# State-space scan: output product and odd input products on GpSimd, outputs summed by identity products on TensorE

### What is the reference?

```python
dt = soft_clamp(jax.nn.softplus(x @ Wdt.T + bdt), 0.001, 0.1, 0.5)
B_param = x @ WB.T
C_param = x @ WC.T
A = -jnp.exp(soft_clamp(A_log, -5.0, 5.0, 0.5))
dA = jnp.exp(soft_clamp(dt[..., None] * A[None, None], -8.0, 8.0, 0.5))
dB = dt[..., None] * B_param[:, :, None, :]
def step(h, inp):
    dAt, dBt, xt, Ct = inp
    h = dAt * h + dBt * xt[..., None]
    h_norm = jnp.sqrt(jnp.sum(h * h, axis=(1, 2), keepdims=True))
    scale = jnp.minimum(20.0 / (h_norm + 1e-08), 1.0)
    h = h * scale
    y = jnp.einsum('bdn,bn->bd', h, Ct) + Dp * xt
    return (h, y)
```

### What was edited?

VectorE keeps the scans and the input products of the even states. ScalarE copies B of every odd state and C of every state from PSUM to SBUF; from there GpSimd makes the input products of the odd states and all products with C. The sum over states is made by TensorE in PSUM banks 6 and 7, as a product of the identity with each f32 product tile, and ScalarE copies it to y once per sequence. On VectorE the input product of state n+1 stands ahead of the scan of the odd state n.

```diff
+        b_sb = k_words[:, 5120:6144]
+        c_sb = k_words[:, 3072:5120].rearrange("p (i t) -> p i t", i=2)
@@ pe_scan
+                    def sum_y(n):
+                        if n == 0:
+                            pe.wait_ge(y_added, b)
+                        pe.wait_ge(hc_done, N_ST * b + n + 1)
+                        for c in range(CPB):
+                            ins = pe.matmul(psum[:, 6 + c, :], ident[:, :], hc[:, n % 2, c * CH:(c + 1) * CH],
+                                            start=n == 0, stop=n == N_ST - 1)
+                        ins.then_inc(hc_used, 1)
                     for n in range(N_ST):
-                        pe.wait_ge(u_done, N_ST * b + n)
+                        pe.wait_ge(u_done, N_ST // 2 * b + (n + 1) // 2)
+                        pe.wait_ge(b_copied, N_ST // 2 * b + n // 2)
                         for c in range(CPB):
                             ins = pe.matmul(psum[:, c, :], sel[0:96, n, :], bc[0:96, ds(b * S + c * CH, CH)],
                                             start=True, stop=True)
                         ins.then_inc(bb_full, 1)
-                        pe.wait_ge(hc_done, N_ST * b + n)
+                        pe.wait_ge(c_copied, N_ST * b + n)
                         for c in range(CPB):
                             ins = pe.matmul(psum[:, 2 + c, :], sel[0:96, N_ST + n, :], bc[0:96, ds(b * S + c * CH, CH)],
                                             start=True, stop=True)
                         ins.then_inc(cb_full, 1)
+                        if n >= 2:
+                            sum_y(n - 2)
                         if n:
                             norm(n - 1)
+                    sum_y(N_ST - 2)
                     norm(N_ST - 1)
+                    sum_y(N_ST - 1)
@@ act_scan
                     for n in range(N_ST):
+                        if n % 2:
+                            act.wait_ge(bb_full, N_ST * b + n + 1)
+                            act.wait_ge(u_pool, N_ST // 2 * b + n // 2)
+                            act.activation(b_sb.rearrange("p (c t) -> p c t", c=CPB), psum[:, 0:2, :], ACT.Copy)\
+                               .then_inc(b_copied, 1)
                         act.wait_ge(scan_done, N_ST * b + max(n - 1, 0))
                         settled(act)
                         link(act.activation(d_a[:, n % 2, :], seq(dt, b), ACT.Tanh, scale=a16_f[:, n:n + 1]))
                         act.activation(d_a[:, n % 2, :], d_a[:, n % 2, :], ACT.Exp, scale=16.0).then_inc(da_ready, 1)
+                        act.wait_ge(cb_full, N_ST * b + n + 1)
+                        act.wait_ge(hc_done, N_ST * b + max(n - 1, 0))
+                        act.activation(c_sb[:, n % 2, :].rearrange("p (c t) -> p c t", c=CPB), psum[:, 2:4, :], ACT.Copy)\
+                           .then_inc(c_copied, 1)
                         if n:
                             squares(n - 1)
                     squares(N_ST - 1)
+                    act.wait_ge(hc_used, N_ST * (b + 1))
+                    act.activation(seq(y_t, b).rearrange("p (c t) -> p c t", c=CPB), psum[:, 6:8, :], ACT.Copy)\
+                       .then_inc(y_added, 1)
@@ dve_scan
+                def inputs(b, n):
+                    i = N_ST * b + n
+                    dve.wait_ge(bb_full, i + 1)
+                    if n >= 2:
+                        dve.wait_ge(scan_done, i - 1)
+                    dve.tensor_tensor(two(u_in[:, n % 2, :]), psum[:, 0:2, :], two(seq(dtx, b)), ALU.mult)\
+                       .then_inc(u_done, 1)
+
                 with dve.Fori(0, B) as b:
+                    inputs(b, 0)
                     for n in range(N_ST):
                         i = N_ST * b + n
-                        dve.wait_ge(bb_full, i + 1)
-                        dve.tensor_tensor(two(u_in[:, n % 2, :]), psum[:, 0:2, :], two(seq(dtx, b)), ALU.mult)\
-                           .then_inc(u_done, 1)
-                        dve.wait_ge(u_done, i + 1)
+                        if n % 2 and n + 1 < N_ST:
+                            inputs(b, n + 1)
+                        if n % 2:
+                            dve.wait_ge(u_pool, N_ST // 2 * b + n // 2 + 1)
+                        else:
+                            dve.wait_ge(u_done, N_ST // 2 * b + n // 2 + 1)
                         dve.wait_ge(da_ready, i + 1)
                         dve.wait_ge(sq_ready, N_ST * b + max(n - 1, 0))
+                        dve.wait_ge(hc_done, N_ST * b + max(n - 1, 0))
                         dve.tensor_tensor_scan(h_st[:, n % 2, :], d_a[:, n % 2, :], u_in[:, n % 2, :], 0.0,
                                                ALU.mult, ALU.add).then_inc(scan_done, 1)
-                        dve.wait_ge(scan_done, i + 1)
-                        dve.wait_ge(cb_full, i + 1)
-                        dve.wait_ge(y_added, N_ST * b + max(n - 1, 0))
-                        dve.tensor_tensor(two(hc[:, n % 2, :]), psum[:, 2:4, :], two(h_st[:, n % 2, :]), ALU.mult)\
-                           .then_inc(hc_done, 1)
@@ pool_scan
                     for n in range(N_ST):
-                        pool.wait_ge(hc_done, N_ST * b + n + 1)
+                        i = N_ST * b + n
+                        if n + 1 < N_ST and n % 2 == 0:
+                            pool.wait_ge(b_copied, N_ST // 2 * b + n // 2 + 1)
+                            pool.wait_ge(scan_done, N_ST * b + max(n, 0))
+                            settled(pool)
+                            pool.tensor_tensor(u_in[:, 1, :], b_sb, seq(dtx, b), ALU.mult).then_inc(u_pool, 1)
+                        pool.wait_ge(c_copied, i + 1)
+                        pool.wait_ge(scan_done, i + 1)
+                        pool.wait_ge(hc_used, N_ST * b + max(n - 1, 0))
                         settled(pool)
-                        if n == 0:
-                            ins = pool.tensor_copy(seq(y_t, b), hc[:, 0, :])
-                        else:
-                            pool.wait_ge(y_added, N_ST * b + n)
-                            settled(pool)
-                            ins = pool.tensor_tensor(seq(y_t, b), seq(y_t, b), hc[:, n % 2, :], ALU.add)
-                        ins.then_inc(y_added, 1)
+                        pool.tensor_tensor(hc[:, n % 2, :], c_sb[:, n % 2, :], h_st[:, n % 2, :], ALU.mult)\
+                            .then_inc(hc_done, 1)
```

More of the change, by code:

```diff
@@ L1028, in ssm @@
             sm = (var_ready, stats_ready, h_ready, ht_full, ht_ready)
[L1029 to L1032, removed]
+            (bb_full, cb_full, u_done, da_ready, scan_done, sq_ready, sq_used, c_copied, hc_done, hc_used, y_added, norm_read,
+             flag_ready, s_link, t_link, y_ready, yt_full, yt_read, b_copied, u_pool) = signals(
+                tag, "bb_full cb_full u_done da_ready scan_done sq_ready sq_used c_copied hc_done hc_used y_added "
+                "norm_read flag_ready s_link t_link y_ready yt_full yt_read b_copied u_pool")
             wdt, wbc, a_log = wq[:, 0, :], wk[:, 0, 0:2 * N_ST], wk[:, 1, 0:N_ST]
@@ L1177, in act_scan @@
                     squares(N_ST - 1)
+                    act.wait_ge(hc_used, N_ST * (b + 1))
+                    act.activation(seq(y_t, b).rearrange("p (c t) -> p c t", c=CPB), psum[:, 6:8, :], ACT.Copy)\
+                       .then_inc(y_added, 1)
             def dve_scan(dve):
+                two = lambda a: a.rearrange("p (c t) -> p c t", c=CPB)
+                def inputs(b, n):
[5 more added lines that the diff above has]
+                       .then_inc(u_done, 1)
@@ L1180, in dve_scan @@
                 dve.wait_ge(dt_done, 2 * B)
                 with dve.Fori(0, B) as b:
+                    inputs(b, 0)
                     for n in range(N_ST):
                         i = N_ST * b + n
-                        two = lambda a: a.rearrange("p (c t) -> p c t", c=CPB)
-                        dve.wait_ge(bb_full, i + 1)
-                        dve.tensor_tensor(two(u_in[:, n % 2, :]), psum[:, 0:2, :], two(seq(dtx, b)), ALU.mult)\
-                           .then_inc(u_done, 1)
@@ L1191, in dve_scan @@
                         dve.tensor_tensor_scan(h_st[:, n % 2, :], d_a[:, n % 2, :], u_in[:, n % 2, :], 0.0,
                                                ALU.mult, ALU.add).then_inc(scan_done, 1)
-                        dve.wait_ge(scan_done, i + 1)
-                        dve.wait_ge(cb_full, i + 1)
-                        dve.wait_ge(y_added, N_ST * b + max(n - 1, 0))
-                        dve.tensor_tensor(two(hc[:, n % 2, :]), psum[:, 2:4, :], two(h_st[:, n % 2, :]), ALU.mult)\
-                           .then_inc(hc_done, 1)
+                    dve.wait_ge(scan_done, N_ST * (b + 1))
@@ L1209, in pool_scan @@
                     for n in range(N_ST):
-                        pool.wait_ge(hc_done, N_ST * b + n + 1)
-                        settled(pool)
-                        if n == 0:
-                            ins = pool.tensor_copy(seq(y_t, b), hc[:, 0, :])
-                        else:
```

(11 more changed lines are left out.)

### Where does the old version spend its time?

The page is one execution under the profiler, slowest core; times in us unless marked ns, Lnnn a source line. Parts: engine busy times, 40 slices in busy tenths (PEclk is TensorE's granted clock), DMA queues, the critical chain, the costliest instruction groups (busy, mean ns, idle before and its releaser), DMA issues.

```text
span 3848.9 us, 54876 instructions
## 1 busy us (share of the span) xinstructions
PE 3139.2 (82%) x17528; PEld 1323.2 (34%) x17528; DVE 2664.3 (69%) x5187; ACT 1682.5 (44%) x2192; POOL 381.5 (10%) x327
## 2 busy tenths in 40 slices
PE   4599999899974444465999998999748999999996
PEld 1133444366641000121444343666521222222224
DVE  7677777255547999886777772555578887878843
ACT  1045555633215555310555555332101666666673
POOL 5100000000001333350000000000040000000001
PEclk8589999999986555575999998999865999999997
DMA  3300110000000000022010000000060011111000
GB/s 86 88 17 17 25 25 17 1 1 0 0 10 0 0 0 0 16 57 78 17 25 25 17 17 1 1 0 1 6 148 19 20 25 30 30 28 30 18 5 26
DMA packets 63563, 89.03 MB, mean 23 GB/s; under 512 B 11240, under 2 KB 38376, under 8 KB 62568
## 3 DMA queue, kind: packets, MB, share of 16 engines
q1 hardware_dynamic: 63320, 85.86, 9.0%
HBM read 59.87 MB, written 22.54 MB: 21 GB/s over the span
## 4 chain that ended last, share of the span: by engine, by line
PE 61%; DVE 22%; issue 9%; POOL 3%; ACT 2%; SPq 1%; DMA 1%; DVEq 0%; POOLq 0%; ACTq 0%
PE psum L394 15%; PE psum L461 13%; PE psum L732 11%; PE psum L488 9%; DVE q_stack L1191 6%; PE psum L721 6%; DVE m_max L526 5%; DVE m_max L528 4%; DVE q_stack L1186 2%; ACT e_t L619 2%; PE psum L397 1%; PE psum L492 1%; PE psum L202 1%; PE psum L427 1%; PE psum L903 1%
## 5 line engine op out<-in xcount | busy, mean ns | idle before, releaser
L619 ACT ACTIVATE e_t<-psum 128x1024 f32<-128x1024 f32 (+3 forms) x1280 | 1105.0, 897 | 711.6 <-PE psum L488 383.2
L394 PE MATMUL psum<-k_stack,q_stack 96*128 96x512 bf16 (+3 forms) x2560 | 883.3, 379 | 181.5 <-DMA k_stack<-k_dram 69.5
L526 DVE TENSOR_REDUCE m_max<-psum 128x1 f32<-128x512 f32 (+3 forms) x1536 | 792.7, 554 | 317.4 <-PE psum L394 173.5
L528 DVE TENSOR_REDUCE m_max<-psum 128x4 f32<-128x512 f32 x1024 | 650.0, 686 | 154.8 <-PE psum L394 147.6
L488 PE MATMUL psum<-q_stack,k_stack 120*128 120x512 bf16 (+4 forms) x2560 | 719.2, 352 | 32.3 <-issue 22.9
L461 PE MATMUL psum<-e_t,v_unit 128*9 128x512 f32 (+3 forms) x5120 | 594.0, 535 | 1.1 <-ACT e_t L619 0.7
L394 PEld LDWEIGHTS psum<-k_stack,q_stack 96*128 96x128 bf16 x2560 | 224.7, 98 | 1019.6 <-DVE m_max L528 450.2
L732 PE MATMUL psum<-h_t,k_stack 128*128 128x512 f32 x1024 | 466.9, 600 | 8.5 <-DVE e_t L820 8.5
L820 DVE TENSOR_TENSOR e_t<-e_t,psum 128x512 f32<-128x512 f32 x256 | 175.4, 688 | 289.6 <-ACT e_t L861 288.1
L861 ACT ACTIVATE e_t<-psum 128x512 f32<-128x512 f32 x256 | 152.0, 597 | 498.5 <-PE psum L732 498.4
L488 PEld LDWEIGHTS psum<-q_stack,k_stack 97*128 97x128 bf16 (+1 forms) x2560 | 242.7, 99 | 235.3 <-ACT e_t L619 72.4
(11 more groups left out here) (164 smaller groups left out, 2497.8 us busy)
## 6 DMA issues: line engine op xcount, KB each, us to landing
q_stack<-q_dram SPq DMA_DIRECT2D x144, 192.0 KB
q_dram<-q_parts SPq DMA_DIRECT2D x120, 128.0 KB, 2.3
k_stack<-k_dram SPq DMA_DIRECT2D x48, 192.0 KB
k_stack<-k_dram SPq DMA_DIRECT2D x96, 48.0 KB
k_stack<-in_w SPq DMA_DIRECT2D x2, 2048.0 KB, 14.5
k_dram<-k_parts SPq DMA_DIRECT2D x24, 128.0 KB
q_stack<-m_t SPq DMA_DIRECT2D x64, 48.0 KB
q_stack<-in_zero_rows SPq DMA_DIRECT2D x3, 768.0 KB
```

The lines of the kernel that those rows point to most:

```text
L394: ins = pe.matmul(psum[:, n % 2, 0:w], q_stack[0:SROWS, head, qt * P:(qt + 1) * P], k_stack[0:SROWS, g if causal else head, c * CH:c * CH ...
L526: ins = dve.tensor_reduce(m_max[:, qt, s, c:c + 1], psum[:, n % 2, 0:w], AX.X, ALU.max)
L528: ins = dve.tensor_reduce(m_max[:, qt, s, 4 * c:4 * c + 4], psum[:, n % 2, :].rearrange("p (j k) -> p j k", k=P), AX.X, ALU.max)
L619: act.activation(e_t[:, k % 2, 2 * p:2 * p + 2, off:CH], psum[:, 3 + 2 * p:5 + 2 * p, off:CH], ACT.Exp).then_inc(e_ready, 1)
```

### What were the times without the change?

| what | value |
|---|---|
| time, median of 3 runs (lowest to highest) | 3850.11 us (3842.79 to 3851.54) |
| span of the profiled execution | 3848.9 us |
| mean granted TensorE clock, all of the span | 0.862 |
| PE, DVE, ACT, POOL busy, share of the span | 82%, 69%, 44%, 10% |
| scans (line 1191), first start to last start | 1224.4 to 1601.1 us |

### Did it help?

New time over old: 1.0119, so slower.

The changed kernel takes 3895.69 us (3894.63 to 3897.16) beside 3849.89 us, a ratio of 1.0119 (95% interval 1.0105 to 1.0133): 46 us slower. The span of its profiled execution is 3893.1 us, 44.2 us more than before. All of it lies in the stage that was changed: its last scan starts at 1648.8 us, where it started at 1601.1, 47.7 us later, and the layers behind it took no longer than before.

The account below looks back on a forecast made before the run. A loop over each pair of states through TensorE, ScalarE and VectorE, 14.35 us against 12.06: seven pairs 100 us, sequence end 17, four sequences 468 in place of 386, +82 or 3932; less a small part for TensorE's clock, 3926, range 3880 to 3958.

Parts of the forecast that it names:

- What bounded the kernel before: Changed stage before: VectorE's input product 1.21, scan 3.6 and output product 1.22 us make 6.03 us a state, 386 for 64.
- its saving: VectorE, without the output product and half the input products: alone this would leave about 4.2 us a state.
- orders inside the engines close a loop over two states: B(n+1) stands behind the squares' sum of n-1, input n+2 ahead of scan n+1: 14.35 us a pair against 12.06.
- strongest rival: B's are there in time, ScalarE's 4.9 us a state bounds the stage: about 3795 us; chance of any faster end 0.06.
- Which chain closes it: Pair of states: the loop through ScalarE, TensorE and VectorE closes it; GpSimd's operations (7.1 us) and identity products hide beside it.
- loop through ScalarE: Squares, TensorE's matmuls, copy of B, Tanh, Exp, copy of C, then VectorE's input and scan: 14.0 us, with handovers 14.35.
- the stretch between the engines: GpSimd's concurrent 2.35 us operation is supposed to stretch a scan from 2.29 to 3.6 us.
- The size of the pair: Loop over two states: terms sum to 14.0 us, with handovers 14.35, against 12.06 before; seven pairs make 100 us.
- TensorE's two matmul pairs: In the loop, two pairs of matmuls take about 2.0 us at the low clock, counted on two visits.
- ScalarE's five operations: In the loop: copy of B about 1.1, Tanh 1.13, Exp 1.06, copy of C 1.1, square 1.06 us.
- the end: End of a sequence: last scan, GpSimd product, identity product and copy of y before the next Tanh add about 17 us.
- The scan at its minimum in the loop: Scan n+1 on VectorE takes its minimum, 2.29 us, as GpSimd has finished by then.
- the two levels before: Scans of the kernel before have two levels, suggesting 2.29 us alone and 3.6 beside GpSimd's operation.

### Why was the prediction right in its sign and its range, and where a step of it missed?

The kernel became 46 us slower (3850 to 3896), where 76 us slower (3926) with a range of 3880 to 3958 was forecast.

**The main cause.** The input product of every odd state was moved to GpSimd, and with it came an order in which VectorE makes the input product of the next even state ahead of the odd scan, though its B is the last thing that TensorE gets to. A pair of states so takes up to 13.5 us in place of 12.1 (12.0 to 13.5 in the six pairs behind the first of a sequence). With that one input product put behind the odd scan, and nothing else touched, the kernel took 3850.3 us, 45 us less and level with the kernel before. The rest of the cause is why it was then only level. With the odd input products back on VectorE, and the output products and identity products left as the change has them, the kernel took 3776.9 us. So the change as a whole is made of three parts, each good to some 3 us: about -73 us by moving the output products from VectorE to GpSimd and the additions from GpSimd to TensorE, +73 us by the odd input products on GpSimd, with ScalarE's copy of B that they need, even in the better order (3776.9 to 3850.3), and +45 us by the order.

**Why the odd input product costs so much even then.** A scan and a GpSimd product do not advance together. A scan takes 2.29 us alone and up to 4.3 beside a GpSimd product that began before it; a product takes 2.35 alone and up to 4.16 beside a scan that began before it. The Trainium skill, "SBUF — State Buffer", "Who interferes with whom", states that a VectorE instruction with two SBUF inputs contends with a GpSimd instruction that reads SBUF, that the pair of ports which the two engines share is an exclusive lock, and that the order of issue decides who blocks. The traces agree, save that the later one ends 2.15 us after the earlier one, so that 0.14 to 0.2 us of its own length are done beforehand. So a pair must hold two scans (4.6) and as many GpSimd operations as it has: two give 9.3 us, and 2 x 4.68 = 9.4 was measured with the odd input products on VectorE; three give 11.6, and 11.3 in the shortest steady pairs and 11.7 on average was measured once the order was mended. VectorE's input product, which reads one operand from PSUM, takes 1.2 us beside a GpSimd product too, so moving it took nothing off the shared sum and added 2.35 us to it: 32 pairs x 2.35 = 75 us, against 73 measured. That the two are so close is in part chance, since the shared operations alone explain the pairs of 11.3 us and not those of up to 12.6, in which TensorE was late. One more GpSimd operation of 1.27 us in every pair lengthened the kernel by 37 us, 1.2 us a pair, though GpSimd is idle for some 4 us of each.

**What bounded the kernel before: right.** The prediction took input product, scan and output product on VectorE, 6.03 us a state. The chain of waits before runs through VectorE alone there, and VectorE is busy for 376 of the stage's 386 us. That taking work from it could pay was right too, but its saving was overestimated: it counted about 4.2 us a state if output product and half the input products left VectorE, and with the order mended about 5.9 was measured (half of 11.7), because GpSimd's three products of a pair share with its two scans. With the output product alone taken off VectorE it was 4.68.

**That orders inside the engines close a loop over two states: right.** It was argued from the program order that B waits behind the sum of squares and that the next input product stands ahead of the odd scan. Putting that input product later, alone, took 45 us back. The prediction's strongest rival, that B would be there in time, ScalarE's own 4.9 us a state would bound the stage and the kernel would take about 3795 us, fell: VectorE waited 209 us for B in the stage. (64 x 4.9 = 314 us in place of 386 is 3778 us; where the other 17 us of the rival's figure come from, the prediction does not say.)

**Which chain closes it: wrong.** The prediction said that GpSimd's operations, 7.1 us a pair, and the identity products hide beside a loop through ScalarE. This is the step that failed. In a steady pair the longest chain was scan 2.29, GpSimd's output product 4.16, identity product 3.78, sum of squares 0.94, B 0.98, input product 1.14: 13.5 us with the handovers. The loop through ScalarE was about 12.9, and only in the first one or two pairs of a sequence was it the later one. GpSimd's operations took 8.9 us a pair in place of 7.1. With the sum of squares moved a state later, which opens only the ScalarE loop, the steady pair stayed at 13.46 us and the kernel gained 22 us (3873.2), most of it in the first pairs of each sequence; with the even scan held back, which shortens only the GpSimd chain, it gained 17 us (3879.0); with both, 44 us (3851.8). The prediction gave the identity product no price of its own, and at the low clock it takes 3.78 us. And it used the stretch between the engines for the scan alone: that a scan under way would stretch GpSimd's product from 2.35 to 4.16 it put at nothing.

**The size of the pair: too large.** 14.35 us was the sum, 13.53 was measured in a steady pair, and the loop that was summed measured 12.9. Two terms were too big. TensorE's two matmul pairs were counted twice at 2.0 us; one of the two visits came at 2.4 GHz and took 1.1 (0.59 us a pair of matmuls in place of 1.01). And ScalarE's five operations were put at 5.45 us, the sum of their lengths, and took 5.0, as most of them start about 0.1 us before the one ahead ends and the copies last 1.02 us, not 1.1. Over a sequence, seven pairs were put at 100 us and took 89; the end was put at 17 and took 19.6; four sequences so took about 435 us and not 468. That the time still came into the range owes something to luck: the range was drawn around a loop that did not close the steady pair, and the chain that did happened to be only 0.7 us longer than that loop.

**The scan at its minimum in the loop: right, with the price moved elsewhere.** The median scan was 2.28 us after, as the prediction supposed from the two levels before. But the stretch did not vanish: it went to GpSimd's output product of the odd state, which took 4.16, and that was on the chain.

### What carries over to other kernels?

Before a tile operation is moved from VectorE to GpSimd, see in the trace whether an operation of either engine has two lengths; if the longer one is the one that overlaps the other engine's, as here, count the two engines as one resource for such operations: the sum of both is a bound, whatever their idle times say. An operation that reads PSUM and costs 1.2 us may be worth more where it is than as 2.35 us of a resource that is already full. When a product is prefetched, look at what must have run ahead of its source on the engine that makes it: prefetching something that is ready last puts a whole chain ahead of the work that was ready first.

### What did the runs show of the hardware that was not expected?

- Which of two overlapping operations is stretched depends on which starts first. Before, GpSimd's addition started 0.9 us ahead of the scan, stayed at 2.35 and the scan took 3.61 (its row is below); after, GpSimd's product started when the scan of the even state had been running for 0.3 us and took 4.16, while that scan stayed at 2.27. Adding a wait that keeps them apart made the kernel 17 us faster.

```profile
1402.62 3.61 DVE L1191 TENSOR_TENSOR_SCAN q_stack<-q_stack 128x1024 f32<-128x1024 f32 x1
```

- TensorE's granted clock went both ways within each pair of states: the identity product that came after a wait for GpSimd, 1.7 us in which TensorE did nothing, took 3.78 us at a granted clock of 0.50, and the one that started 6 us after it, behind 2 us of other matmuls, took 1.88, in every steady pair. Over the stage the granted clock was 0.74 to 0.76 in place of 0.50. With the odd input products on VectorE, where the identity products hardly waited for GpSimd (5.9 us in the stage in place of 46.8), it was 0.93. The Trainium skill, "TensorE: Matmul & The Clock Gate", "What's actually happening", gives two states, 1.2 and 2.4 GHz; the two lengths, 3.78 and 1.88 us, agree with that.
